# The prologue of a three-phase transformer and graph kernel: identity matmuls first, modulation columns in two steps, waits on single weight parts, three evictions on VectorE

**Profile.** The page is one execution under the profiler, slowest core; times in us unless marked ns, Lnnn a source line. Parts: engine busy times, 40 slices in busy tenths (PEclk is TensorE's granted clock), DMA queues, the critical chain, the costliest instruction groups (busy, mean ns, idle before and its releaser), DMA issues.

```text
span 729.7 us, 17172 instructions
## 1 busy us (share of the span) xinstructions
PE 653.6 (90%) x5496; PEld 565.5 (77%) x5496; DVE 468.7 (64%) x1010; ACT 477.3 (65%) x1709; POOL 337.3 (46%) x390
## 2 busy tenths in 40 slices
PE   5799999999999999999999985899889898988983
PEld 4588888888888888888888874899667777777763
DVE  5556665765666666666576554576467677868672
ACT  4786787797797787778779772688435444444531
POOL 1344444444445335444544344466526465555643
PEclk9999999999999999999999999899889999999996
DMA  7202022112102202202201211134111111111001
GB/s 232 71 20 56 14 54 53 28 39 53 51 17 53 58 10 57 57 10 58 53 25 36 54 43 37 59 108 124 59 42 30 53 36 58 39 48 43 30 15 30
DMA packets 57757, 36.77 MB, mean 50 GB/s; under 512 B 15536, under 2 KB 54480, under 8 KB 57728
## 3 DMA queue, kind: packets, MB, share of 16 engines
q1 hardware_dynamic: 54480, 27.80, 14.1%
q0 software_dynamic: 3248, 8.61, 3.8%
HBM read 30.05 MB, written 6.34 MB: 50 GB/s over the span
## 4 chain that ended last, share of the span: by engine, by line
PE 65%; DVE 14%; ACT 12%; issue 6%; DMA 1%; POOL 1%; DVEq 0%; SPq 0%; ACTq 0%; POOLq 0%
PE banks L570 9%; PE banks L559 7%; PE banks L585 7%; ACT p L697 7%; PE banks L1509 6%; PE banks L532 5%; PE banks L533 4%; PE banks L534 4%; PE banks L1072 4%; PE banks L1520 4%; DVE g_w L1701 3%; DVE g_w_max L1699 3%; ACT g_w L1612 3%; DVE banks L1690 2%; PE banks L543 2%
## 5 line engine op out<-in xcount | busy, mean ns | idle before, releaser
L482 POOL TENSOR_TENSOR p<-p,p_rsum 128x512 f32<-128x512 f32 x128 | 130.5, 1040 | 128.2 <-DVE p_rsum L798 128.2
L697 ACT ACTIVATE p<-banks,neg_max 128x128 f32<-128x128 f32 x512 | 182.4, 393 | 0.0
L675 ACT ACTIVATE wide<-banks 128x512 f32<-128x512 f32 x128 | 78.4, 612 | 72.9 <-PE banks L534 70.5
L697 ACT ACTIVATION_READ_ACCUMULATOR p<-banks,neg_max 128x1 f32 x512 | 120.3, 235 | 0.0
L809 DVE COPY oT<-banks 128x512 f32<-128x512 f32 x64 | 44.1, 689 | 77.0 <-PE banks L585 77.0
L791 DVE TENSOR_REDUCE neg_max<-banks 128x8 f32<-128x1024 f32 x64 | 77.5, 1212 | 18.1 <-PE banks L559 16.7
L570 PE MATMUL banks<-ident,p 128*128 128x128 f32 x512 | 74.5, 279 | 15.8 <-DVE oT L809 15.8
L532 PE MATMUL banks<-xT_hi,w_qkv_hi 128*128 128x256 f32 x256 | 83.4, 326 | 3.8 <-DVE w_qkv_lo L196 2.5
L559 PE MATMUL banks<-wide 64*128 64x128 f32 x1024 | 74.4, 285 | 0.3 <-ACT wide L675 0.2
L570 PEld LDWEIGHTS banks<-ident,p 128*128 128x128 f32 x512 | 55.7, 140 | 24.4 <-issue 17.8
L533 PE MATMUL banks<-xT_lo,w_qkv_hi 128*128 128x256 f32 x256 | 73.3, 286 | 0.0
(11 more groups left out here) (147 smaller groups left out, 1468.1 us busy)
## 6 DMA issues: line engine op xcount, KB each, us to landing
early<-in_mask SPq DMA_DIRECT2D x16, 220.0 KB
early<-in_mask SPq DMA_DIRECT2D x80, 44.0 KB
x_in<-in_x SPq DMA_DIRECT2D x16, 128.0 KB, 2.1
x_gb<-in_x SPq DMA_DIRECT2D x16, 128.0 KB, 2.2
gate_msa<-rows_scratch SPq DMA_DIRECT2D x16, 128.0 KB, 3.1
gate_b_out<-rows_scratch SPq DMA_DIRECT2D x16, 128.0 KB, 3.5
f_x_in<-x_scratch SPq DMA_DIRECT2D x16, 128.0 KB, 2.4
f_x_res<-x_scratch POOLq DMA_DIRECT2D x16, 128.0 KB, 2.8
```

Source lines behind the costliest of these rows:

```text
L482: pool.tensor_tensor(p[:, par, heads, :], p[:, par, heads, :], p_rsum[:, par, heads].unsqueeze(2).broadcast_to([128, 4, T]), ALU.mult).the ...
L675: act.activation(dst, proj_ps[k % 2], ACT.Copy).then_inc(proj_saved[k % 2], 1)
L697: act.activation(p[:, par, m, :], s_ps[par][:, e, j, :], ACT.Exp, bias=neg_max[:, par, 4 * e + j:4 * e + j + 1], accum_out=p_sum[:, par, m ...
```

**Old kernel.**

| | before |
|---|---|
| time, median of 3 runs | 730.18 us (729.4 to 735.07) |
| time of the profiled execution | 731.24 us |
| its span in the trace | 729.7 us |
| instructions | 17172 |
| TensorE matmuls busy, whole span | 653.6 us (90%) |
| ScalarE / VectorE / GpSimd busy, whole span | 477.3 / 468.7 / 337.3 us |
| 5 to 10 us: TensorE / VectorE / ScalarE busy | 3.92 / 2.95 / 2.06 us |
| 10 to 15 us: the same | 3.06 / 4.39 / 3.08 us |
| 15 to 20 us: the same | 4.92 / 2.37 / 2.27 us |
| 20 to 25 us: the same | 3.70 / 2.62 / 4.39 us |
| 25 to 30 us: the same | 4.62 / 2.64 / 4.83 us |
| 30 to 35 us: the same | 2.59 / 2.24 / 4.23 us |
| 60 to 70, 70 to 100, 100 to 140 us: TensorE busy | 9.31, 29.31, 39.31 us |

**Reference program.**

```python
# x (32, 128, 128), c = cond_1024 (32, 1, 128), all float32
mod = silu(c) @ W_mod + b_mod
sh_msa, sc_msa, g_msa, sh_mlp, sc_mlp, g_mlp = split(mod, 6)
h = layernorm(x) * (1 + sc_msa) + sh_msa
q, k, v = split(h @ W_qkv, 3)                    # 16 heads of 64
x = x + g_msa * (softmax(q k^T / 8) v @ W_out + b_out)
x = x + g_mlp * ff(layernorm(x) * (1 + sc_mlp) + sh_mlp)
# then a graph attention over x with 16 heads and biases summed from the mask (32, 128, 128, 11)
```

**Patch.** Sixteen matmuls of the identity by itself go in front of TensorE's program. The load of c is issued ahead of that of x, and that of W_self after the third part of W_qkv. The two columns of the modulation that pair 0 needs first are evicted first, the other three after two parts of the weights are split, and pair 0 is modulated before any part is split. The first projections wait for the very part that they read. The matmuls of the gate rows move behind the first four projections. VectorE evicts three tiles of the prologue (V0[0], QK1[2], V0[1]) that ScalarE evicted. The waits for the last weights move into the bodies, and body 1 is written out, so that the loop has one iteration less.

```diff
     COL_OF = (0, 1, 3, 4, 5)
+    WARM = 16
+    def load_condition(sp):
+        sp.dma_start(cT[:], a["cT"]).then_inc(cond_loaded, 16)
     def sync(sp):
-        sp.dma_start(cT[:], a["cT"]).then_inc(cond_loaded, 16)
...
         for n in ORDER:
...
-            if n == 0:
+            if n == ORDER[2]:
                 sp.dma_start(g.w_self[:],
...
-    def save_columns(dve):
+    def save_columns(dve, part):
...
-        for n, j in enumerate(COL_OF):
+        for n, j in list(enumerate(COL_OF))[part]:
...
         last.then_inc(cols_saved, 1)
+    def wait_first_columns(dve):
         dve.wait_ge(cols_saved, 1)
     def save_rows(dve):
         dve.wait_ge(small_loaded, 16 * 3)
+        dve.wait_ge(cols_saved, 2)
...
     def tensor(pe):
+        pe.wait_ge(ident_steps, 2)
+        for n in range(WARM):
+            pe.matmul(g.bank[2][:, 0:128], g.ident[:], g.ident[:], start=True, stop=True)
         pe.wait_ge(silu_steps, 3)
         pe.wait_ge(wmod_loaded, 16)
...
         last.then_inc(cols_ready, 1)
+    def make_rows(pe):
         pe.matmul(row_ps[:, 0, :], siluT[:], w_mod[:, ROW_OF, :], start=True, stop=True)
         pe.wait_ge(wself_loaded, 16)
         pe.matmul(row_ps[:, 1, :], cT[:], g.w_self[:, 1, :], start=True, stop=True).then_inc(rows_ready, 1)
-        pe.wait_ge(ident_steps, 2)
+    def wait_high(pe, steps):
+        pe.wait_ge(hi_ready, steps)
+    def wait_columns(pe):
+        pe.wait_ge(cols_saved, 2)
...
     def run_bodies(eng, body):
         body(0)
-        with eng.Fori(1, PAIRS - 2) as i:
+        body(1)
+        with eng.Fori(2, PAIRS - 2) as i:
...
     def sync(sp):
...
+        setup.parts["load_condition"](sp)
         load_x(sp, 0)
...
     def gpsimd(pool):
         def body(i):
             normalise(i, 1)
+            if isinstance(i, int) and i == 0:
+                pool.wait_ge(g.kept_loaded, KEPT * 16)
...
-        pool.wait_ge(g.kept_loaded, KEPT * 16)
         run_bodies(pool, body)
...
-        def project_qk(i, k):
+        def project_qk(i, k, split_steps=(0, 0)):
...
+                if split_steps[which]:
+                    setup.parts["wait_high"](pe, split_steps[which])
                 pe.matmul(dst, g.wq_hi[:, cols], xT_hi[:], start=True, stop=False)
                 pe.matmul(dst, g.wq_hi[:, cols], xT_lo[:], start=False, stop=False)
+                zero_wait(pe, g.split_ready, split_steps[which])
                 last = pe.matmul(dst, g.wq_lo[:, cols], xT_hi[:], start=False, stop=True)
...
         def project_out(i):
             wait_bank(pe, i, OUT)
+            if isinstance(i, int) and i == 1:
+                pe.wait_ge(g.kept_loaded, KEPT * 16)
+                pe.wait_ge(g.split_ready, 7)
...
         turn_x(-1)
         pe.wait_ge(xT_split, 2)
-        pe.wait_ge(g.split_ready, 2)
-        for k in QK0:
+        project_qk(-1, QK0[0], split_steps=(1, 2))
+        for k in QK0[1:]:
             project_qk(-1, k)
-        pe.wait_ge(g.split_ready, 4)
-        project_qk(-1, QK1[0])
+        setup.parts["make_rows"](pe)
+        project_qk(-1, QK1[0], split_steps=(3, 4))
+        setup.parts["wait_columns"](pe)
         scores(0, 0, -1, QK0)
...
-        pe.wait_ge(g.kept_loaded, KEPT * 16)
-        pe.wait_ge(g.split_ready, 7)
         run_bodies(pe, body)
...
     def scalar(act):
...
         exps(0, 0, 0, 8)
-        save_v(-1, V0[0], 0, 0)
-        save_qk(-1, QK1[2])
         save_qk(-1, QK1[3])
         exps(0, 1, 0, 8)
-        save_v(-1, V0[1], 0, 1)
         run_bodies(act, body)
     def vector(dve):
...
+        def save_first(k, dst):
+            dve.wait_ge(proj_full[k % 2], task_count(-1, k))
+            dve.tensor_copy(dst, proj_ps[k % 2]).then_inc(proj_saved[k % 2], 1)
...
         ln_apply(0)
-        part["save_columns"](dve)
-        part["split"](dve, 0)
+        part["save_columns"](dve, slice(0, 2))
+        part["wait_first_columns"](dve)
         modulate(-1)
-        for k in range(1, 4):
+        for k in range(2):
+            part["split"](dve, k)
+        part["save_columns"](dve, slice(2, 5))
+        for k in range(2, 4):
             part["split"](dve, k)
         part["save_rows"](dve)
         part["split"](dve, 4)
         ln_moments(1)
+        row_max(0, 0)
         dve.wait_ge(ln_stats_made, 6)
         ln_aggregate()
+        save_first(V0[0], v[:, 0, 0:512])
         part["split"](dve, 5)
+        row_max(0, 1)
+        save_first(QK1[2], qk[:, (QK0 + QK1).index(QK1[2])].rearrange("p w b t -> p (w b t)"))
+        invert_sums(0, 0)
+        ln_apply(1)
+        save_first(V0[1], v[:, 1, 0:512])
         part["split_w1"](dve)
-        row_max(0, 0)
-        ln_apply(1)
-        row_max(0, 1)
-        invert_sums(0, 0)
         run_bodies(dve, body)
```

More of the change, by code:

```diff
@@ L214, in tensor @@
         pe.matmul(row_ps[:, 1, :], cT[:], g.w_self[:, 1, :], start=True, stop=True).then_inc(rows_ready, 1)
-        pe.wait_ge(ident_steps, 2)
+    def wait_high(pe, steps):
+        pe.wait_ge(hi_ready, steps)
+    def wait_columns(pe):
+        pe.wait_ge(cols_saved, 2)
     return Programs(sync=sync, gpsimd=gpsimd, tensor=tensor, scalar=scalar, store_rows=store_rows, wait_rows=wait_rows,
                     make_silu=make_silu, save_columns=save_columns, save_rows=save_rows, split=split,
-                    split_w1=split_w1)
+                    split_w1=split_w1, make_rows=make_rows,
+                    wait_columns=wait_columns, wait_high=wait_high, wait_first_columns=wait_first_columns,
+                    load_condition=load_condition)
 def edge_phase(nc, g, ctx):
```

**Predicted.** The prologue was taken to hang on the modulation chain and TensorE up to 20 us, then ScalarE to 34 us, its gain reaching the end; 2.2 + 1.8 us, 4 us, gave 726.2 us, range 722.8 to 730.0.

**After the run.** Change in run time: -0.41%.

| | before | changed |
|---|---|---|
| time, median of 20 runs of each | 731.73 us (729.11 to 736.56) | 728.50 us (727.29 to 730.79) |
| ratio, 95% interval | 1 | 0.9959 (0.9944 to 0.9975) |
| profiled execution, its span | 731.24 us, 729.7 us | 728.26 us, 726.8 us |
| column matmuls, start and duration | 5.48, 2.31 us | 7.40, 1.20 us |
| first projection starts | 11.94 us | 11.02 us |

By the ratio the changed kernel is 3.0 us faster (0.41% of 731.73), with an interval of 1.8 to 4.1 us; the medians are 3.2 us apart. In these two traces the lead is 0.5 us at the first scores, 2.1 us before unit 2's exponentials, 0.9 us one body later, 1.0 us at the end of the attention phase and 2.9 us at the end of the span. So the prologue wins 2.1 us, body 0 gives 1.1 back, and 1.9 us appear in a phase that the change does not touch.

A forecast was written before the change was run, and what follows sets the result against it.

The forecast's parts named there:

- the two gains that were added up: Prologue: 2.2 us from TensorE's earlier full rate plus 1.8 us from evictions leaving ScalarE, 4 us in all.
- Three tiles of 0.60 us leave ScalarE, 1.8 us: Prologue, ScalarE's busiest stretch (20 to 34 us): moving three evictions off it saves 1.8 us.
- VectorE, busy for half of it, has room: Same stretch: VectorE can take the three evictions; its reordering delays the first row maximum little.
- If they lift the rate before 11.94, about 24 matmuls save 0.09 us each, 2.2 us: First projections, from 11.94 us: identity matmuls starting near 1.8 us bring full rate early, saving 2.2 us.
- the slow case: Identity matmuls reach 8.7 us, rate falls awaiting the modulated tile, mask's load enters ScalarE's path: about 732 us.
- The projections start about when they did: Prologue: columns 1.4 to 2 us late, offset by 0.5 + 0.7 us and 1.3 us, leave the 11.94 us start about unchanged.
- The burst: Sixteen identity matmuls at TensorE's start: last 6.9 us, end at 8.7 us, or near 8.0 if the rate rises.
- 0.5 + 0.7 + 1.3 = 2.5 us: Before first projection: two-column eviction, moved gate rows, earlier modulation give 0.5 + 0.7; not awaiting two splits, 1.3 us.
- Past the first 60 us TensorE is busy for 90% and more: After the prologue: TensorE is busy for 90% and more, and the change leaves that work alone.
- Undiminished: From prologue to kernel end: what the prologue gains or loses should reach the end in full.
- The other body written out and the moved waits bring nothing: Attention bodies: writing out the other body and moving the waits gain nothing.
- The mask's load may cost part: Mask's load, following the same row store as before: may cost part of the 4 us gain.

**Why the prediction was right in the whole, and where it was off.**

Main cause. The change is worth 3.0 us (ratio 0.9959, 0.9944 to 0.9975), and the part of it that is shown is the three evictions on VectorE: 1.6 us. Between the first scores and the exponentials of unit 2 (the third unit of scores) the five traces with these evictions on VectorE take 10.86 to 10.89 us and the three with them on ScalarE 12.47 to 12.50. With the evictions put back alone the stage took 12.47 us, and the kernel's median was 1.3 us above the changed kernel's (0.5 us by the ratios, 0.9971 against 0.9964, whose intervals overlap). The lead is not lost behind that stage: from the start of these exponentials TensorE goes on after 5.56 to 5.58 us in every trace, and between the casts of the mask in body 1 and in the last body every trace takes 369.5 to 369.6 us. Only a half-rate stretch between the two, in body 0 (the attention of the first pair), differs. The other 1.4 us (0.2 to 2.5, if 1.6 is taken off the interval of the whole) have no single owner: the parts ahead of the first scores, the moved waits, and chance in where half-rate stretches fall.

The forecast was 726.2 us, 4 us off the 730.2 us then known; measured were 728.5 against 731.7. That the whole came out near 4 us is in part luck: of the two gains that were added up, one came and the other did not, and what filled the gap was not forecast. Point by point:

- "Three tiles of 0.60 us leave ScalarE, 1.8 us": measured 1.6. Right. "VectorE, busy for half of it, has room" held only just: from 20 to 30 us VectorE went from 2.62 and 2.64 to 4.80 and 4.89 busy us of every 5, and from 20.43 to 23.46 us the chain of waits now runs over it.
- "If they lift the rate before 11.94, about 24 matmuls save 0.09 us each, 2.2 us": this is the term that was mis-sized. The identity matmuls did lift the rate; the column matmuls took 1.2 instead of 2.3 us. But TensorE then waited 2.2 us for the modulated tile, and the forecast took the rate to outlast that wait. It did in one of four traces, where the first scores came at 16.90 us against 18.10 before. In the changed kernel's first trace the rate fell at 12.7 us, and 15 of the 24 matmuls of the first four projections took 0.21 us; in the other two it had fallen before the first projection, and all 24 did. I had priced that fall only as part of the slow case. Over the four traces with identity matmuls the first scores started at 16.9, 17.6, 19.1 and 19.1 us; over the four without, at 18.1, 18.2, 17.6 and 18.3. With the identity matmuls taken out alone the median was 729.05 us, with them 728.95, and the ratios were 0.9959 and 0.9964: the term is zero within what the runs can tell, and not 2.2 us.
- "The projections start about when they did": 11.02 us in one trace and 11.6 to 11.9 in three, against 11.94 before. Right. The burst was to end at 8.0 to 8.7 us; the column matmuls behind it started at 7.40 us in the first trace and at 7.95 to 8.29 in the others, and were complete 0.8 and 1.4 to 1.7 us later than before, against the 1.4 to 2 forecast. From the last column matmul to the first projection it took 2.4 us instead of 4.1, which gives back 1.7 us. The forecast had 0.5 + 0.7 + 1.3 = 2.5 us there and so counted one split of 0.69 us twice. Late columns and shorter chain roughly cancel, and with all parts ahead of the first scores put back these scores started at 17.63 us, as in the changed kernel's first trace (17.64).
- "Past the first 60 us TensorE is busy for 90% and more": true of the attention phase (406.95 of the first 430 us), not of what follows. From 440 to 470 us it was busy for 19.66 of 30 us, from 515 to 545 for 24.07. These phases differ from trace to trace by up to 3.2 us.
- "Undiminished": not in body 0. TensorE waits there 3.5 us for VectorE's oT, in the kernel before too, and then works 3.4 or 6.9 us at half rate (1.2 GHz). In the two first traces it was 3.4 us before and 6.9 after, which turned a lead of 2.1 us into 0.9. With that wait filled by fourteen identity matmuls the stretch was absent, and the next 24.0 to 25.2 us shrank to 22.7. From the cast of body 1 to the last one the lead is kept.
- "The other body written out and the moved waits bring nothing": with everything ahead of the first scores and the evictions put back the ratio was 0.9993 (0.9970 to 1.0015), and the medians were 730.96 and 732.55 us, a quotient of 0.9978. In the trace of that kernel every mark up to the last cast (429.8 us) stands within 0.1 us of the kernel before. It agrees there; the times leave up to 0.3% open.
- "The mask's load may cost part": it cost nothing. The cast follows unit 2's last exponential without a gap.

The late phase, the feed-forward and graph phases behind the last cast, needs care. In the first pair of traces it gave the changed kernel 1.9 of its 2.9 us. A kernel with only the moved waits, whose last cast stood within 0.1 us of the old one, also had 1.8 us less there, and the changed kernel again had 296.8 us where it first had 298.1. Its length goes with the granted clock between 515 and 545 us: 296.8 to 298.2 us at 0.89, 299.7 to 300.0 at 0.77. A difference between two single traces there cannot be put down to the change.

The Trainium skill (TensorE: Matmul & The Clock Gate, Part 1, "What's actually happening") says that the throttled state is the default and that activity releases it. The traces agree: 0.21 us a matmul in every first projection without identity matmuls, 0.11 to 0.12 us at first in two of the four traces with them. The same section calls what watches the activity free-running, not reset by a kernel's start, and the transition point therefore variable. The traces show the variation, though not its reason: the changed kernel lost the rate at 12.7 us in one execution and kept it in the other.

What stays open: how the 1.4 us divide between the parts ahead of the first scores (0.6 us by the medians, with intervals of nearly 2 us either way), the moved waits, and chance. No run let the identity matmuls of the prologue reach up to the first projection, so what the early rate is worth when it lasts is seen only in the one trace where it did.

**What to carry to other kernels.**

Find the engine that the chain of waits names in a stretch and move evictions off it: that gain was the same 1.6 us in every trace. Then look at the engine that takes them, since here it joined the chain. Matmuls that only raise TensorE's rate are best placed right up to the work that is to profit: with a wait of 2.2 us between them and it the gain was a matter of chance, and filling a wait of 3.5 us directly ahead of the work removed the half-rate stretch in the one trace taken. Before a lead of a us or two is explained, cut the trace into stages and compare it with a second trace of the same kernel.

**What the runs showed of the hardware.**

- The same program, after the same 2.17 us without a matmul, kept TensorE's full rate once and lost it for 3.4 us once. In two other kernels with the same instructions up to there it was lost for 6.8 and 6.9 us. The first scores moved by 2.2 us for it (16.9 to 19.1).
- The fall can come late: TensorE was at work again from 11.02 us at 0.12 us a matmul and slowed at 12.7 us. In the two other kernels the granted clock fell between 11 and 11.5 us, before work went on at 11.9. Over ten such stretches in the prologue and in body 0, the five in which the rate fell after work had gone on lasted 3.4 us, and the five in which it fell before lasted 6.8 to 6.9 us.
- A half-rate stretch of 3.4 us in body 0 cost 1.3 us (24.0 against 22.7), one of 6.9 us 2.4 us.
- W_mod, 384 KB, took 3.1 to 4.7 us from issue to landing in these runs. In the four traces without the burst ahead of them, the column matmuls wait for it.
